# Scan scores of levels 1 to 5: one matmul over all key blocks, diagonal blocks taken out by ScalarE

### What is the reference?

```python
def _L1_attn_ref(x, W_in, b_in, W_qkva, b_qkva, W_y, b_y, W_out, b_out, h0_re, h0_im):
    u = jax.nn.silu(x @ W_in.T + b_in)
    qkva = (u @ W_qkva.T + b_qkva).reshape(b, Ls, Hh, Dd, 4, 2)      # 8 heads of 32
    c = jax.lax.complex(qkva[..., 0], qkva[..., 1])
    q, k, v, a = (c[..., 0], c[..., 1], c[..., 2], c[..., 3])
    mag2 = a.real * a.real + a.imag * a.imag
    a = a * (jax.lax.rsqrt(mag2) * jax.nn.sigmoid(jnp.log(mag2)))
    kv = jnp.einsum('blhd,blhe->blhde', k, v)
    kv = kv.at[:, 0].add(a[:, 0, ..., None] * h0)
    def comb(c1, c2):
        a1, x1 = c1
        a2, x2 = c2
        return (a1 * a2, a2 * x1 + x2)
    _, h = jax.lax.associative_scan(comb, (a[..., None], kv), axis=1)
    y = jnp.einsum('blhd,blhde->blhe', q, h)
```

### What does the change do?

For steps 1 to 5 a matmul now takes all 128 keys of a head (a 32 by 128 weight tile) with the step's 64 queries in both parts, so that a head, sequence and part need one matmul where there were four; off-diagonal blocks are computed and not used. For steps 2 to 5 ScalarE copies the four diagonal blocks from the banks into a tile `raws` (four instructions, each of 32 partitions and 512 elements), and VectorE copies them under the mask in one instruction for all four heads instead of one per head. For step 1 VectorE takes the blocks from the banks itself, in four instructions of 32 partitions and 512 elements. For step 0 the matmuls stay, and one masked copy takes four heads. TensorE may refill the banks after ScalarE's copies (`block_ok`).

```diff
@@ tiles
+        raws = [TTb[:, i] for i in range(HG)]
-        bank = [ctx.enter_context(nc.psum_tensor(f"bank{i}", [P, 512], F32)) for i in range(8)]
+        banks_ = ctx.enter_context(nc.psum_tensor("banks", [P, 8, 512], F32))
+        bank = [banks_[:, i, :] for i in range(8)]
-        masked = signal("masked", rest=48)
+        masked = signal("masked", rest=12)
+        block_ok = signal("block_ok", rest=8)
@@ ScalarE
+                    def take_blocks(k, hg):
+
+                        act.wait_ge(*at(scored, 2 * k + hg + 1))
+                        if k > 2:
+                            act.wait_ge(*at(masked, 2 * (k - 1) + hg + 1))
+                        half = BLK // 2
+                        for n in range(NCH):
+                            blk = slice(BLK * n, BLK * n + BLK)
+                            ins_ = act.activation(
+                                raws[hg][blk].rearrange("p (h g t) -> p h g t", h=HP, t=half),
+                                banks_[blk, 4 * hg:4 * hg + HP, :].rearrange("p h (g c) -> p h g c", g=2 * B)
+                                [:, :, :, half * n:half * n + half], ACT.Copy)
+                        ins_.then_inc(*up(block_ok, me))
+
                     act.wait_ge(*at(zeroed, 2))
                     fill_state(0)
+                    act.wait_ge(*at(q_ready, 3 * HG))
+                    act.wait_ge(*at(k_ready, HG))
+                    for k, hg in itertools.product(range(2, INNER + 1), range(HG)):
+                        take_blocks(k, hg)
@@ VectorE, take_scores
-                        for h in range(HP):
-                            if k == 0:
-                                dst = near_score[:, h].rearrange("p b r (n m) -> p (b r) n m", m=m)
-                            else:
-                                dst = near_score[:, h].rearrange("p b r (n two m) -> p (b r) n two m", two=2, m=m)[:, :, :, 1]
+                        if k == 0:
                             dve.copy_predicated(
-                                dst, allow.unsqueeze(1).to_broadcast([P, 2 * B, width // m, m]),
-                                bank[4 * hg + h][:, 0:2 * B * width].rearrange("p (g n m) -> p g n m", g=2 * B, m=m))\
+                                near_score.rearrange("p h b r t -> p h (b r) t"),
+                                near_masks[:, 0:BLK].bitcast(I32).unsqueeze(1).unsqueeze(1).to_broadcast([P, HP, 2 * B, BLK]),
+                                banks_[:, 4 * hg:4 * hg + HP, 0:2 * B * BLK].rearrange("p h (g t) -> p h g t", g=2 * B))\
                                 .then_inc(*up(masked, me))
+                        elif k == 1:
+                            for n in range(NCH):
+                                blk = slice(BLK * n, BLK * n + BLK)
+                                ins_ = dve.copy_predicated(
+                                    near_score[blk].rearrange("p h b r (j two) -> p h (b r) j two", two=2)[:, :, :, :, 1],
+                                    allow[blk].rearrange("p n m -> p (n m)").unsqueeze(1).unsqueeze(1)
+                                    .to_broadcast([BLK, HP, 2 * B, width]),
+                                    banks_[blk, 4 * hg:4 * hg + HP, :].rearrange("p h (g c) -> p h g c", g=2 * B)
+                                    [:, :, :, width * n:width * n + width])
+                            ins_.then_inc(*up(masked, me))
+                        else:
+                            dve.wait_ge(*at(block_ok, 2 * (k - 2) + hg + 1))
+                            dve.copy_predicated(
+                                near_score.rearrange("p h b r (n two m) -> p (h b r) n two m", two=2, m=m)[:, :, :, 1],
+                                allow.unsqueeze(1).to_broadcast([P, HP * 2 * B, width // m, m]),
+                                raws[hg].rearrange("p (g n m) -> p g n m", n=width // m, m=m)).then_inc(*up(masked, me))
@@ TensorE, level
-                            if lev <= INNER:
-                                pe.wait_ge(*at(masked, HP * (2 * lev + hg + 1)))
+                            if lev < 2:
+                                pe.wait_ge(*at(masked, 2 * lev + hg + 1))
+                            elif lev <= INNER:
+                                pe.wait_ge(*at(block_ok, 2 * (lev - 2) + hg + 1))
...
-                                for x in range(HP * NCH if lev < INNER else 2 * HP if lev == INNER else HP):
+                                for x in range(HP * NCH if k == 0 else 2 * HP if lev == INNER else HP):
...
-                                    if lev < INNER:
+                                    if k == 0:
                                         n = (h + x // HP) % NCH
                                         keys = slice(BLK * n, BLK * n + BLK)
                                         q = q[:, :, keys]
-                                        if k:
-                                            q = q.rearrange("p r (n two m) -> p r n two m", two=2, m=1 << lev)[:, :, :, 1]
-                                        width = 2 * BLK if k == 0 else BLK
+                                        width = 2 * BLK
+                                    elif lev < INNER:
+                                        keys = slice(0, SEG)
+                                        q = q.rearrange("p r (n two m) -> p r n two m", two=2, m=1 << lev)[:, :, :, 1]
+                                        width = SEG
```

More of the change, by code:

```diff
@@ L825, in lay_near @@
                     def lay_near(hg):
-                        act.wait_ge(*at(masked, HP * (2 * INNER + hg + 1)))
+                        act.wait_ge(*at(masked, 2 * INNER + hg + 1))
                         for pair in range(2):
@@ L966, in turn @@
                              kpT_ok, xx_ok, wt_ok, o_sq, ot_ok, exp_ok, sg_ok, u_ok, plane_ok, mag_root,
-                             hx_ok, laid, laid_middle, y2_ok, kt_ok, y3_ok, h_tok_ok, rt_root, rt_exp])
+                             hx_ok, block_ok, laid, laid_middle, y2_ok, kt_ok, y3_ok, h_tok_ok, rt_root, rt_exp])
                 act.sem_inc(started.handle, 1)
```

### What does the profiler show before the change?

The page is one execution under the profiler, slowest core; times in us unless marked ns, Lnnn a source line. Parts: engine busy times, 40 slices in busy tenths (PEclk is TensorE's granted clock), DMA queues, the critical chain, the costliest instruction groups (busy, mean ns, idle before and its releaser), DMA issues.

```text
span 3923.4 us, 112483 instructions
## 1 busy us (share of the span) xinstructions
PE 2883.7 (73%) x51136; PEld 2151.2 (55%) x51136; DVE 2113.1 (54%) x4928; ACT 928.3 (24%) x1820; POOL 652.6 (17%) x682
## 2 busy tenths in 40 slices
PE   4268669867885898488749875986678466999990
PEld 3254357435743674466447545743564346888880
DVE  4446766576658556856685577658543841000004
ACT  0212133113311431142223213311321131222220
POOL 0314200410060006002500330042000000000006
PEclk8578767867786878587858776886769578999995
DMA  2122201210021122012201220121011005555545
GB/s 78 22 55 49 45 3 50 65 30 33 30 66 20 40 39 59 10 39 50 49 9 40 60 45 4 44 65 32 9 46 41 4 15 189 198 195 191 197 156 174
DMA packets 230141, 249.52 MB, mean 64 GB/s; under 512 B 147360, under 2 KB 187168, under 8 KB 227360
## 3 DMA queue, kind: packets, MB, share of 16 engines
q1 hardware_dynamic: 223520, 225.54, 20.1%
q0 software_dynamic: 6144, 16.79, 1.4%
HBM read 196.15 MB, written 46.14 MB: 62 GB/s over the span
## 4 chain that ended last, share of the span: by engine, by line
PE 63%; issue 14%; DVE 8%; POOL 5%; ACT 4%; DMA 1%; SPq 0%; POOLq 0%; DVEq 0%
PE bank L1780 13%; PE bank L2075 10%; PE bank L2278 7%; PE bank L2297 7%; PE bank L2013 4%; POOL arena L1672 3%; PE bank L2090 2%; PE bank L2095 2%; PE bank L1790 2%; PE bank L1907 2%; POOL arena L1716 2%; PE bank L1912 2%; PE bank L1917 1%; PE bank L2035 1%; PE bank L1886 1%
## 5 line engine op out<-in xcount | busy, mean ns | idle before, releaser
L1672 POOL TENSOR_TENSOR arena<-arena 128x1 f32<-128x1 f32 (+30 forms) x496 | 435.1, 907 | 639.4 <-DMA arena<-n_d 467.9
L2075 PE MATMUL bank<-arena 32*32 32x32 f32 (+1 forms) x13824 | 205.6, 253 | 232.2 <-issue 226.0
L2075 PE MATMUL bank<-arena,xn 32*32 32x32 f32 (+1 forms) x13824 | 203.4, 258 | 226.2 <-issue 226.2
L1693 POOL DMA_INDIRECT h_d<-h_tok,pos_now x64 | 66.2, 1035 | 1753.5 <-DVE pos_now L1537 1736.5
L1128 DVE TENSOR_REDUCE arena<-arena 128x1 f32<-128x1 f32 (+30 forms) x496 | 243.7, 502 | 173.3 <-POOL arena L1672 168.9
L1780 PE MATMUL bank<-hT,ring 128*128 128x512 f32 x640 | 316.1, 647 | 8.2 <-DVE arena L1272 8.2
L2075 PEld LDWEIGHTS bank<-arena 32*32 32x32 f32 x13824 | 181.8, 134 | 254.3 <-issue 241.2
L2075 PEld LDWEIGHTS bank<-arena,xn 32*32 32x32 f32 x13824 | 179.3, 135 | 242.6 <-issue 242.1
L2278 PE MATMUL bank<-arena 128*128 128x256 f32 x1248 | 276.6, 380 | 0.0
L2297 PE MATMUL bank<-arena 128*128 128x256 f32 x1248 | 275.6, 379 | 0.0
L2278 PEld LDWEIGHTS bank<-arena 128*128 128x128 f32 x1248 | 237.7, 191 | 32.8 <-issue 0.4
(11 more groups left out here) (332 smaller groups left out, 5185.8 us busy)
## 6 DMA issues: line engine op xcount, KB each, us to landing
arena<-in_w_ring SPq DMA_DIRECT2D x78, 1024.0 KB, 5.0
ring<-in_w_ring SPq DMA_DIRECT2D x104, 512.0 KB, 4.9
arena<-h_d SPq DMA_DIRECT2D x39, 256.0 KB, 5.3
y_d<-arena SPq DMA_DIRECT2D x39, 256.0 KB, 5.8
n_d<-NA SPq DMA_DIRECT2D x8, 1024.0 KB, 3.9
arena<-n_d SPq DMA_DIRECT2D x16, 512.0 KB, 8.1
u_d<-arena SPq DMA_DIRECT2D x8, 1024.0 KB, 3.8
NA<-u_d SPq DMA_DIRECT2D x32, 256.0 KB, 5.9
```

Of the source, the lines that this page charges most:

```text
L1672: pool.tensor_tensor(part, Usub[:, c, 0:t, 0:t], Nsub[:, c, t, 0:t].unsqueeze(1).to_broadcast([P, t, t]), ALU.mult)\
L2075: i_ = mm(bank[4 * hg + h][keys, b * width:(b + 1) * width], K2[rows_, r, b, keys], q, start=(r == 0), stop=(r == 1), skip_group_check=True)
```

### What were the times without the change?

| | |
|---|---|
| median of 3 runs | 3893.76 us (3890.83 to 3897.11) |
| the profiled execution | 3925.24 us, span 3923.4 us |
| TensorE busy | 2883.7 us (73%), 51136 matmuls and as many weight loads |
| VectorE busy | 2113.1 us (54%), 4928 instructions |
| ScalarE busy | 928.3 us (24%), 1820 instructions |
| GpSimd busy | 652.6 us (17%), 682 instructions |
| chain that ended last | PE 63%; issue 14%; DVE 8%; POOL 5%; ACT 4% |
| granted TensorE clock over the span | 0.78 |

### What was expected?

TensorE's many small matmuls were taken to bound the nearly balanced levels, with VectorE the bound afterwards. Idle time -90, copies -19 and level 1's copies +32 sum to -77 us: 3817 us, range 3790 to 3855.

### Faster or slower?

The edit saved 1.2% of the run time.

| | before | changed |
|---|---|---|
| median, measured side by side | 3892.3 us | 3846.24 us |
| lowest to highest, 4 runs each | 3890.12 to 3897.11 | 3842.73 to 3847.57 |
| ratio, 95% interval | | 0.9876 (0.986 to 0.9892) |
| profiled execution | 3925.24 us | 3847.57 us |

The account below looks back on a forecast made before the run.

Parts of the forecast that it names:

- What bounded the levels was the number of TensorE instructions: In levels 1 to 5, 64 matmuls replace 256, 3.5 to 5 us for 7.3; VectorE loses 90 of 98.3 us idle.
- The wide weight loads overlap: Levels 1 to 5 on TensorE: 64 matmuls with 128-wide loads take 3.5 to 5 us per head group.
- The feared case: 128-wide loads don't overlap across row groups: 7.4 us per level, TensorE still bounds, 3915 us; slower had chance 0.05.
- ScalarE is hidden: ScalarE's four added copies, 2.6 us, run while VectorE works on the other head group.
- VectorE's own copies: Masked copies in the levels: 19 us saved over sixteen head groups; level 1 gives back 21 to 43, say 32 us.
- Stages behind: The stages after the scan's levels shift earlier unchanged.

### Why was the prediction right in kind and the gain smaller than forecast?

The kernel became 46.1 us faster (forecast: 77) because VectorE no longer waits for TensorE in the levels: 98.3 us of idle time fell to nothing. More than half of that was given back by step 1, whose masked copies on VectorE grew by 61.6 us. The prediction calls the steps levels; they are steps 1 to 5 here.

**What bounded the levels was the number of TensorE instructions: right, and the main cause.** The prediction said that 256 small matmuls per step and head group keep TensorE 7.3 us, mostly in gaps where nothing is waited for, while VectorE idles 98.3 us over the kernel; with 64 wide ones in their place VectorE would be the bound. In the changed kernel a step takes TensorE at most 3.80 us and that idle time is zero. With the matmuls alone made narrow again, all else as changed, the kernel took 3944.95 us, 99 us above the changed one, and VectorE idled 91.8 us more. With VectorE's copies alone merged and the matmuls as before, it took 0.9994 of the time before (0.998 to 1.0008).

**The wide weight loads overlap: right.** The feared case was that loads of 128 columns run one after another, at 7.4 us per step. At a granted clock of 0.50 (1.2 GHz), 64 pairs of load and matmul took 3.80 us, 59 ns a pair, about what 64-column loads took in the last level before (64 in 3.69 us). The Trainium skill ("TensorE: Matmul & The Clock Gate", "LDWEIGHTS (loading the stationary operand)") puts a load at the number of columns over 1.2, whatever the rows; for 128 columns that makes 107 ns, an estimate from that page's figure. The Trainium skill (same page, "Part 3: Packing small matmuls") also says that a load overlaps running matmuls only where the row group differs. The trace agrees: neighbouring matmuls of the program belong to different heads, so to different groups of 32 rows, and a pair every 59 ns is less than one such load, so loads must have run side by side as well.

**ScalarE is hidden: right.** Its four copies take 2.39 us per step and head group (2.6 forecast) and VectorE's copy never waited for them. ScalarE's busy time rose by 150.5 us (928.3 to 1078.8). TensorE waited for these copies 9.9 us in all, while VectorE had no idle time left at the line that had waited 98.3 us.

**VectorE's own copies: the term that was mis-sized.** The forecast had them add 13 us net (32 for step 1 less 19 for the rest); they added 51 us. Step 1 was the error. A copy of 512 elements there was put at 0.64 to 1.0 us, from 0.32 us for a copy of 128, as if a good part of the 0.32 us were a fixed cost. The fixed part is nearly nothing there: four copies of 128 took 1.28 us before, and one of 512 takes 1.28 us too, 2.5 ns an element. These copies cost by the elements of a partition and not by the partitions: one of 512 elements took 1.28 us on 32 partitions in the changed kernel and on 128 partitions where step 1 was made narrow again. Taking the blocks out in four instructions of 32 partitions runs 4 x 512 elements where 4 x 128 did before. So 5.16 us stands where 1.28 stood, 62 us over the sixteen head groups and segments ((5.16 - 1.28) x 16) instead of 32, and outside the 21 to 43 us that were thought possible. With step 1 alone put back to narrow matmuls and one full-width masked copy, the kernel took 3786.38 us, a gain of 102.2 us over the kernel before instead of 46.1. The other copies gave 10 us instead of 19: step 2's did not get shorter (1.28 to 1.30 us), steps 3 to 5 saved 0.17 us each (0.88 to 0.71) and not 0.24.

**The sum.** Forecast: -90 - 19 + 32 = -77 us. Measured in rows: -98.3 of idle time, -10.2 and +61.6 of copies, -46.9; by the clock -46.1. The 38 us more of copying alone would have put the forecast at the upper edge of its range (3855 us); 8 us more of idle time removed than was counted moved the measured time further inside, and that part is luck.

**Stages behind: right, within what the traces can tell.** They were to shift earlier unchanged. In the first segment the last level's two groups of 64 matmuls look slower, windows of the kernel before and of the changed one (us, PE, PEld, DVE, ACT, POOL busy, then the granted clock):

```profile
542.70:548.10 5.40, 5.40 (x128) 5.36 (x128) 5.23 (x16) 4.56 (x12) 0.00 (x0) 0.64 0.03 6
```

```profile
538.40:545.00 6.60, 6.60 (x129) 6.43 (x129) 6.39 (x18) 4.94 (x12) 0.00 (x0) 0.55 0.01 2
```

TensorE had stood idle 6.87 us before it there (3.37 us before the change), and the mean granted clock of the window, a mixture of 0.50 and 1.00, was 0.55 instead of 0.64. But one segment misleads: summed over all eight segments, the last level takes 47.5 us before and 46.8 us in the changed kernel, from the first to the last of these matmuls.

### What carries over to other kernels?

Before an engine is relieved, look at how much its partner idles for it (here 98.3 us): that is the most that relieving it can give, and whatever the change adds to the partner's work comes straight off, because the partner is then the bound. What the change saves of the partner's own work begins to count only then: 11 us saved there were worth nothing while TensorE was the bound. A copy out of diagonal blocks costs VectorE once per block of partitions, so a wide matmul whose blocks VectorE must take out itself can lose by the copies what it won by the instructions; give that work to an idle engine, or leave that step narrow, which was the best mix measured (3786 us). Price a copy by its elements per partition and by the run length of its destination, from a row with the same run length.

### What did the runs show of the hardware?

- A masked copy on VectorE (fp32, 512 elements a partition) took 1.28 to 1.30 us where the destination runs are one or two elements long, and 0.69 to 0.71 us where they are four or more. Plain additions to the same strided places do not show this: the addition that writes a step's new queries (512 elements) took 691 to 694 ns at every level.
- Its price did not depend on the partitions (32: 0.69 us, 128: 0.69 us at long runs) and hardly on the source (four PSUM banks 686 ns, SBUF 694 to 713 ns).
- Matmuls and loads of 32x32 come in bursts of 128 pairs in 1.5 us with gaps of about 2 us, some 7.5 us for 256, in three kernels whose VectorE and ScalarE work differs; 64 of 32x128 ran without such a gap.
- The DMA queue "instruction" moves one packet of 16 KB for 256 instructions of TensorE (402 packets before, 282 with 30720 matmuls and loads fewer, 306 with step 1 narrow again and 24576 fewer than before). In the kernel before, each of the 199 gaps begins within 1 us of such a packet's start. That TensorE waits there for its next instructions was read from the traces and not tested.
